# Weight quantisation ahead of a fused RWKV and SwiGLU layer: wide gate/up rows, down weights inside the pipeline's filling

## The edit

- A gate row and an up row lie side by side and are quantised as one 1024-wide row; the reciprocal scales go to PSUM (bank 3) and the squares to PSUM (banks 2 and 6). The maxima of the next row are taken between steps 4 and 5 of this one. There is one grid buffer, so step 6 of a row waits for GpSimd's products of the row before.
- The small loads, except the one of `c`, are issued by SP at row 1 instead of ahead of ScalarE's first square. The first tile's layer norm and shares are spread over rows 4 to 10.
- The projections use two PSUM banks instead of four.
- Each row of down weights is quantised as one 1408-wide row in one of the filling steps j = -5 to -2 of the second block; all of the rows' loops are unrolled.

```diff
+        gu_row = flat(h2)[:, 0:2 * H]
+        gu_grid = flat(hxl)
+        gu_sq = [bank[2][:, :], bank[6][:, :]]
+        gu_inv = bank[3][:, 0:NBW]
+        down_row = flat(h2)
+        down_sq = flat(sg).bitcast(BF16)
+        PR_BANK = (0, 1, 0, 1)
+        def round_row(k, raw, row, r, a, sq, grid, s):
+            if k == 1:
+                ins = nc.vector.tensor_reduce(a, raw.rearrange("p (g j) -> p g j", j=BLOCK), AX.X, ALU.max,
+                                              apply_absolute_value=True)
+            elif k == 2:
+                ins = nc.vector.tensor_scalar(r, a, TIE / 6.0, TINY, ALU.mult, ALU.max)
+            elif k == 3:
+                ins = nc.vector.reciprocal(r, r)
+            elif k == 4:
+                ins = nc.vector.tensor_tensor(to_pairs(row), plain(raw), plain_scale(r), ALU.mult)
+            elif k == 5:
+                ins = nc.vector.scalar_tensor_tensor(row, sq, C0, row, ALU.add, ALU.add)
+            else:
+                ins = nc.vector.scalar_tensor_tensor(grid, sq, C0, row, ALU.add, ALU.subtract)
+            ins.then_inc(s, 1)
...
     # first block, sync
-                    sp.wait_ge(pr_t, reg(sp, r * 4 + 4))
+                        if r > 0:
+                            sp.wait_ge(pr_t, r * 4)
...
     # first block, gpsimd
-                def down_scales(first, end):
...
+                def step(j):
+                    pool.wait_ge(wg_v, wg_done(j, 1))
+                    row_scales(pool, gu_blocks(j), wg_p, lambda k: pool_done(j, k))
+                    if j == 4:
+                        ln1_factors(pool, (0, 0))
+                    pool.wait_ge(wg_v, wg_done(j, 6))
+                    if j > 0:
+                        pool.wait_ge(wg_t, 2 * j)
+                    pool.wait_ge(wg_p, pool_done(j, 3))
+                    for part, scale in zip(gu_parts, (shi_w, slo_w)):
+                        nc.gpsimd.tensor_tensor(paired(part), paired(gu_grid), paired_scale(scale[:, gu_blocks(j)]), ALU.mult
+                                                ).then_inc(wg_p, 1)
...
     # first block, scalar
-                down_columns(KC // 2, KC)
-                act.wait_ge(mod_v, MOD_DONE + 5)
-                ln1_last(act, (0, 0))
-                for m in range(3):
-                    ln1_before(act, (0, 0), m)
-                for m in range(3):
-                    ln1_now(act, (0, 0), m)
+                    if r == 1:
+                        act.wait_ge(mod_v, MOD_DONE + 5)
+                        ln1_last(act, (0, 0))
+                        ln1_before(act, (0, 0), 0)
+                        ln1_before(act, (0, 0), 1)
+                    if r == 2:
+                        ln1_before(act, (0, 0), 2)
+                        ln1_now(act, (0, 0), 0)
+                    if r == 3:
+                        ln1_now(act, (0, 0), 1)
+                        ln1_now(act, (0, 0), 2)
...
     # first block, vector
+                    if j == 0:
+                        quantise_row(0, 1)
+                    for k in (2, 3, 4):
+                        quantise_row(j, k)
+                    if j < IC - 1:
+                        quantise_row(j + 1, 1)
+                    for k in (5, 6):
+                        quantise_row(j, k)
...
-                quantise_down(0, KC // 2)
-                ln1_stats(dve, (0, 0))
-                quantise_down(KC // 2, KC)
...
     # first block, tensor
                         for m in range(4):
+                            if 4 * r + m >= 2:
+                                pe.wait_ge(pr_v, 4 * r + m - 1)
                             pe.wait_ge(pr_in[m], r * 16 + 16)
...
     # second block; fills(g) holds for j = -5 to -2
     # gpsimd, after low_inputs
+                    if fills(g):
+                        r = j + 5
+                        pool.wait_ge(wd_v, wd_done(r, 1))
+                        row_scales(pool, DOWN, wd_p, lambda k: 3 * r + k)
     # scalar, after high_inputs and ahead of ln1_normal
+                    if fills(g):
+                        act.wait_ge(wd_v, wd_done(j + 5, 4))
+                        square(down_sq, down_row).then_inc(wd_s, 1)
     # scalar, at the end of a step
+                    if fills(g):
+                        r = j + 5
+                        for n in range(3):
+                            act.wait_ge(wd_t, r * 3 + (n + 1))
+                            a, z = 4 * n, min(4 * n + 4, IC)
+                            nc.scalar.copy(w_dn[:, :, a:z, r * P:(r + 1) * P].rearrange("p a i n -> p i a n"),
+                                           bank16[1 + n][:, 0:2 * (z - a) * P].rearrange("p (i a n) -> p i a n", a=2, n=P)
+                                           ).then_inc(wd_c, 1)
     # vector, after mix
+                    if fills(g):
+                        quantise_down(j + 5)
     # tensor, after ln1_transpose
+                    if fills(g):
+                        r = j + 5
+                        pe.wait_ge(wd_v, wd_done(r, 8))
+                        if r > 0:
+                            pe.wait_ge(wd_c, 3 * r)
+                        for part in range(3):
+                            transpose_h2(wd_t, part)
```

More of the change, by code:

```diff
@@ L110, in rwkv_swiglu_kernel @@
         ps_inv = [ps_t[:, n * NBH:(n + 1) * NBH] for n in range(3)]
-        small_in = sem("small_in")
+        c_in, small_in = sem("c_in"), sem("small_in")
         wmod_in = [sem(f"wmod_in{n}") for n in range(2)]
@@ L124, in rwkv_swiglu_kernel @@
         wg_c = sem("wg_c")
-        wd_in, wd_s, wd_v, wd_p, wd_t = (sem(n) for n in ("wd_in", "wd_s", "wd_v", "wd_p", "wd_t"))
+        wd_in = [sem(f"wd_in{n}") for n in range(2)]
+        wd_s, wd_v, wd_p, wd_t = (sem(n) for n in ("wd_s", "wd_v", "wd_p", "wd_t"))
         wd_c = sem("wd_c")
@@ L225, in runs, with fills @@
             return not isinstance(t, int) or 0 <= j < TILES
+        def fills(turn):
+            return -5 <= turn[1] < KC - 5
         def later(turn, n):
@@ L374, in scale_parts, with flat, row_scales @@
             nc.gpsimd.tensor_tensor(l_, n_, h_, ALU.subtract).then_inc(s, 1)
-        def times_scale(grid, nb, slot, hi, lo, s):
-            for part, scale in ((hi, shi), (lo, slo)):
-                nc.gpsimd.tensor_tensor(to_pairs(part), plain(grid), plain_scale(scale[:, slot, 0:nb]), ALU.mult).then_inc(s, 1)
+        def flat(v):
+            return v[:, :, :].rearrange("p a n -> p (a n)")
+        amax_w, inv_w, sneg_w, shi_w, slo_w = (flat(v) for v in (amax, inv, sneg, shi, slo))
+        def round_row(k, raw, row, r, a, sq, grid, s):
[13 more added lines that the diff above has]
+            ins.then_inc(s, 1)
+        def row_scales(eng, blocks, s, done):
+            n_, h_, l_ = sneg_w[:, blocks], shi_w[:, blocks], slo_w[:, blocks]
+            nc.gpsimd.tensor_scalar(n_, amax_w[:, blocks], -SW / 6.0, -SW * TINY, ALU.mult, ALU.min).then_inc(s, 1)
+            eng.wait_ge(s, done(1))
+            nc.gpsimd.tensor_copy(h_, n_).then_inc(s, 1)
+            eng.wait_ge(s, done(2))
+            nc.gpsimd.tensor_tensor(l_, n_, h_, ALU.subtract).then_inc(s, 1)
         def aggregate(eng, st, s, value):
@@ L405, in rwkv_swiglu_kernel @@
[L405 to L408, removed]
-        ROWS_DONE, MOD_DONE = 6, 15
[L410 to L440, removed]
+        NBW = 2 * NB
+        gu_src = [tab[:, 2 * n:2 * n + 2, :] for n in range(2)]
@@ new lines, in rwkv_swiglu_kernel, with gu_blocks @@
+        gu_row = flat(h2)[:, 0:2 * H]
+        gu_grid = flat(hxl)
+        gu_parts = [h2l[:, a, :, :].rearrange("p h n -> p (h n)")[:, 0:2 * H] for a in range(2)]
+        gu_sq = [bank[2][:, :], bank[6][:, :]]
+        gu_inv = bank[3][:, 0:NBW]
+        def gu_blocks(j):
+            return slice(NBW * (j % 2), NBW * (j % 2) + NBW)
+        x2_flat = flat(x2)
+        down_src = [h2T[:, :, :, :].rearrange("p a k c -> p (a k c)").bitcast(F32), x2_flat[:, H:H + I]]
+        down_row = flat(h2)
@@ new lines, in rwkv_swiglu_kernel, with each_row, mixer_row @@
+        down_parts = [h2l[:, a, :, :].rearrange("p h n -> p (h n)") for a in range(2)]
+        down_grid = down_parts[1]
+        down_sq = flat(sg).bitcast(BF16)
+        DOWN = slice(0, 2 * NBH)
+        MOD_BANK, AT_BANK = (0, 1, 0, 1, 0, 1), 7
+        PR_BANK = (0, 1, 0, 1)
+        SMALL = 6
+        ROWS_DONE, MOD_DONE = 6, 15
+        MIXED = MODS + 1
+        def each_row(step):
+            for j in range(IC):
+                step(j)
+        def mixer_row(j):
+            return j - MIXED if j >= MIXED else None
@@ L442, in row_tile, with wg_done, pool_done, wd_done @@
+        def wg_done(j, k, m=1):
+            if k == 1:
+                return max(8 * j - 3, 1)
+            if k < 5:
+                return 8 * j + k
+            return 8 * j + 2 * (k - 5) + (m + 6 if j < IC - 1 else m + 5)
+        def pool_done(j, k):
+            return 5 * j + k
+        def wd_done(r, k):
+            return 8 * r + k
         def row_tile(w, r):
```

(230 more changed lines are left out.)

22 lines of the change are left out of this document (11 added, 11 removed).

## What the kernel has to compute

```python
# x: (8, 1024, 512); H = 512, I = 1408, blocks of 16 along the last dimension
def fp4_quant_dequant(x):
    xb = x.reshape(..., x.shape[-1] // 16, 16)
    scale = maximum(max(abs(xb), -1) / 6.0, 1e-12)
    idx = searchsorted(_MID, abs(xb / scale))
    return (_GRID[idx] * sign(xb) * scale).reshape(x.shape)

def fp4_linear(x, w):
    return einsum('bsk,nk->bsn', fp4_quant_dequant(x), fp4_quant_dequant(w))

sa, ca, ga, sb, cb, gb = split6(silu(c) @ wmod)           # ga, gb kept at least 0.25 from zero
h = layernorm(x) * (1 + ca) + sa
x = x + ga * rwkv(h)        # k, v, r projections of time-mixed inputs, a scan over time, then Wo
h = layernorm(x) * (1 + cb) + sb
x = x + gb * fp4_linear(silu(fp4_linear(h, w_gate)) * fp4_linear(h, w_up), w_down)
```

## The kernel as it stood

| | before |
|---|---|
| profiled execution | 2347.34 us, span 2345.7 us |
| busy share of the span | PE 92%, DVE 90%, ACT 57%, POOL 55% |
| chain that ended last | PE 86% (L1118 60%, L1206 19%, L1134 7%) |
| PE busy in the first seven of 40 slices, in tenths | 4 4 2 3 7 9 9 |
| DVE busy in the same slices | 7 9 7 4 7 9 9 |

### One profiled run, no edit

One profiled execution on the slowest core, in us unless ns is written; L12 is line 12 of the kernel. 1 busy time (PEld: TensorE's weight loads), 2 busy tenths in 40 slices (PEclk: granted clock), 3 DMA queues, 4 the chain that ended last, 5 costly groups with the idle time before them and its releaser, 6 DMA issues.

```text
span 2345.7 us, 51740 instructions
## 1 busy us (share of the span) xinstructions
PE 2156.2 (92%) x14272; PEld 1403.3 (60%) x14272; DVE 2103.3 (90%) x3304; ACT 1335.4 (57%) x2790; POOL 1293.2 (55%) x1872
## 2 busy tenths in 40 slices
PE   4423799999999999999999999999999999999977
PEld 1313566666666666666666666666666666666643
DVE  7974799999999999999999999999999999999855
ACT  3546566656666566665566655665656666566211
POOL 6724555556555565555655556655566555565331
PEclk9656899999999999999999999999999999999998
DMA  6401022222223222322222222322222232222221
GB/s 175 167 2 44 25 51 62 62 68 58 53 62 80 58 51 52 80 62 62 48 55 77 66 57 52 72 61 63 62 48 73 56 63 62 69 57 47 53 48 43
DMA packets 302456, 146.93 MB, mean 63 GB/s; under 512 B 266928, under 2 KB 266928, under 8 KB 301112
## 3 DMA queue, kind: packets, MB, share of 16 engines
q1 hardware_dynamic: 295200, 143.01, 25.2%
q10 hardware_dynamic: 6944, 0.29, 0.2%
HBM read 63.47 MB, written 16.86 MB: 34 GB/s over the span
## 4 chain that ended last, share of the span: by engine, by line
PE 86%; DVE 2%; issue 2%; POOL 1%; ACT 1%; DMA 0%; SPq 0%; POOLq 0%; DVEq 0%; ACTq 0%
PE bank L1118 60%; PE bank L1206 19%; PE bank L1134 7%; PE bank L264 1%; DMA h2T<-h2l 0%; POOL rw L836 0%; ACT before L287 0%; DVE tq L353 0%; DVE h2l L360 0%; DVE amax L345 0%; POOL mixed L813 0%; ACT mixed L287 0%; DVE num L1089 0%; DVE h L351 0%; DVE nq L355 0%
## 5 line engine op out<-in xcount | busy, mean ns | idle before, releaser
L1118 PE MATMUL bank<-w_gu,xT 128*128 128x352 f16 x6144 | 929.6, 313 | 14.2 <-DMA xT<-hxl 10.6
L1118 PEld LDWEIGHTS bank<-w_gu,xT 128*128 128x128 f16 x6144 | 600.0, 98 | 343.0 <-DMA xT<-hxl 11.0
L1118 PE MATMUL bank<-mixed,w_pr 128*128 128x256 f16 x4608 | 515.5, 273 | 12.6 <-POOL mixed L813 12.4
L1118 PEld LDWEIGHTS bank<-mixed,w_pr 128*128 128x128 f16 x4608 | 450.7, 98 | 80.7 <-ACT mixed L894 12.8
L1206 PE MATMUL bank<-w_dn,h2T 128*128 128x512 f16 x2112 | 474.5, 384 | 24.2 <-DMA h2T<-h2l 19.1
L1206 PEld LDWEIGHTS bank<-w_dn,h2T 128*128 128x128 f16 x2112 | 207.4, 99 | 267.7 <-DMA h2T<-h2l 22.2
L901 ACT ACTIVATE sg<-bank 128x352 f32<-128x352 f32 x256 | 118.5, 463 | 322.0 <-PE bank L1118 321.1
L365 ACT ACTIVATE sq<-h 128x704 bf16<-128x704 f32 (+1 forms) x143 | 110.9, 776 | 320.1 <-DVE h L351 319.9
L388 POOL TENSOR_SCALAR st<-st 128x1 f32<-128x1 f32 x128 | 118.6, 926 | 302.8 <-DVE st L384 299.7
L287 ACT ACTIVATE before<-bank,a_before 128x128 f32<-128x128 f32 x768 | 274.6, 480 | 16.2 <-ACT before L280 12.8
L287 ACT ACTIVATE mixed<-bank,a_now 128x128 f32<-128x128 f32 x768 | 277.9, 550 | 0.0
(11 more groups left out here) (117 smaller groups left out, 3140.5 us busy)
## 6 DMA issues: line engine op xcount, KB each, us to landing
xa<-in_L_attn_x_dram SPq DMA_DIRECT2D x64, 256.0 KB, 2.7
x<-in_L_attn_x_dram SPq DMA_DIRECT2D x64, 256.0 KB, 2.8
out_dram<-x SPq DMA_DIRECT2D x64, 256.0 KB, 2.0
tab<-mod_dram SPq DMA_DIRECT2D x8, 1024.0 KB, 4.6
h2T<-h2l SPq DMA_TRANSPOSE x256, 2.7
x<-in_L_wmod_dram SPq DMA_DIRECT2D x3, 1024.0 KB, 5.1
mixed<-in_L_wmod_dram SPq DMA_DIRECT2D x3, 1024.0 KB, 6.1
mixed<-in_L_ffn_w_down_dram SPq DMA_DIRECT2D x4, 704.0 KB, 6.1
```

The source lines that it names most:

```text
L1118: last = nc.tensor.matmul(out, left[k][a], right[k][b], start=(k == 0 and i == 0), stop=(k == n - 1 and i == 2))
```

## Timing with the edit

Run time went down by 1.2%.

The changed kernel took 2317.72 us (median of 4 runs, 2316.61 to 2318.63) against 2345.04 us: ratio 0.9884, 95% interval [0.9867, 0.9901], 27.3 us less. The profiled execution took 2318.02 us, with a span of 2316.2 us.

The account below looks back on a forecast made before the run. Ahead of the main loop a chain through VectorE, not TensorE, was taken to bound the kernel. Block end -50, rows -7, filling +23 sum to -34 us: 2312 us, between 2296 and 2328.

Parts of the forecast that it names:

- The end of the first block loses about 50 us: Between last row and second block: 47 us of down weights and most of a 12.85 us wait go, 10 us remains.
- The filling grows by 23 us: Second block's filling: 46 us of moved VectorE work lengthens it by 23 us, some 6 us a step.
- The half: Filling: of 46 us moved, 23 us counted as growth; VectorE had 23 us idle in two windows.
- The rows gain 7 us: First block's gate and up rows: shorter row 0 wait and a wide product, less new-cycle costs, gain 7 us.
- its losing case: Filling takes the whole 46 us, rows' cycle costs 33 us: 29 us more, 2375 us; chance of slower 0.04.
- One wide product with the scales in PSUM replaces the 2.48 us pair beside GpSimd: In the rows: one 1024-wide VectorE operation replaces the 2.48 us pair; counted within the rows' 7 us.
- From the first gate-and-up product on nothing changes: Main loop, from 270.69 us before the change: TensorE is full and nothing of that part is changed.

## Looking back

### Why the prediction was right, and where its sum was off

The main cause: the down weights left a serial stretch between the last row and the second block and went into the filling, where about half of their work fell into time in which VectorE had been idle. With them alone moved back to the end of the first block, everything else as changed, the kernel took 2346.17 us, as before the change (ratio 1.0005), against 2317.72 us with the move. In that comparison the block ends 45.8 us earlier by the move and the filling pays 17.5 us back; the difference, 28.3 us, is as much as the whole gain over the kernel before.

The prediction was faster by 34 us, to 2312 us with a range of 2296 to 2328; measured were 27.3 us and 2317.72 us. That it came so near is in part luck: it was 14 us too hopeful of the rows, and most of that was made up by 1.5 us at the end of the block, 4.5 us in the filling and 3.2 us behind it. Point by point:

- *The end of the first block loses about 50 us: 47 us of down weights and most of the wait for the first tile's layer norm, less a tail of 10 us.* Right: from the last row to the second block it was 59.8 us and is 8.3 us, 51.5 us less.
- *The filling grows by 23 us, half of the moved 46 us.* Right in kind, a little high: VectorE's work there grew by 40.1 us and the filling by 18.5 us. The price is uneven, 4.5, 1.5, 9.5 and 3.0 us in the four steps. It is least in the second step, where VectorE had stood 9.6 us for TensorE ahead of its scan, and most in the third, where it had stood 3.8 us there. But the idle time alone does not set it: in the first step VectorE had stood 11.3 us, and 4.5 us were paid. The half was a guess from the idle time of two windows; it came near the size and does not tell in which step it is paid.
- *The rows gain 7 us.* Wrong in sign, and this is the mis-sized term: they end 6.7 us later (114.62 to 121.34 us), 14 us off. The prediction named the parts of a new cycle, the two projection banks among them, but gave it no term of its own in the 7 us; only its losing case had a price, 3 us on each of 11 rows. Up to row 6 the rows are well ahead (its step 2 comes at 52.17 instead of 63.47 us). Then the last four rows, from step 2 of row 7 on, take 48.1 us instead of 32.9 and lose it all. With two banks TensorE can transpose the third projection only when VectorE has emptied the first; the next projections are loaded only after the last transpose, and the next row's weights queue behind that 1 MB. VectorE takes that row's maxima ahead of its current row's rounding, so it stands: in these four rows 7.6 us for row weights (0.3 us before), 5.6 us for ScalarE's copies out of the two banks and 3.3 us for the last row's squares (neither before). With four banks, and the squares in SBUF to make room, the kernel took 2300.76 us, 17.0 us less; the pitch of these rows fell from 13.4 to 7.9 us, and the rows ended 9.3 us earlier than before the change, near the 7 us that were forecast. With only the row loads put ahead of the projection loads, and two banks, it gained 4.5 us.
- *One wide product with the scales in PSUM replaces the 2.48 us pair beside GpSimd.* Right, and it is the place that counts: 1.22 us with the scales in PSUM, 2.27 us with them in SBUF at the same width, and 2326.11 us for the whole kernel (one run). The Trainium skill, "SBUF — State Buffer", section "SBUF: two separate sides", says that a VectorE operation with two SBUF inputs and a GpSimd operation that reads SBUF exclude each other for the length of an instruction. The trace agrees: the product that started inside GpSimd's 1.91 us ended 1.07 us after it, and with one input in PSUM it took 1.22 us beside it.
- *From the first gate-and-up product on nothing changes.* Nearly: that part is 3.2 us shorter. The first group of 96 products took 16.25 us instead of 16.89, and in the drain at the end a group of 18 products with the down weights took 4.06 us instead of 6.90, at a granted clock of 1.00 instead of 0.58. No work of the change lies there, and why the clock stood otherwise was not tried.

That the gain equals the move doesn't make the other parts free of effect: their gains (some 11 us by row 6, the layer norm out of the serial part) and their loss in the last four rows about cancel in this kernel.

### What to carry to other kernels

Serial set-up work is worth moving under a pipeline's filling when the engine waits there: here 40.1 us of VectorE work cost 18.5 us, from 1.5 us in one step to 9.5 us in another. When buffers are taken away to make an operation cheaper, follow what their release triggers: two PSUM banks fewer tied a 1 MB load to VectorE's last step and cost 17.0 us, more than the cheaper rows had saved. Price each new wait at the transfer that it delays, not at the wait itself.

### What the runs showed of the hardware

- A VectorE product of 128x1024 with one input in PSUM took 1.22 us beside a GpSimd product, and 2.27 us with both inputs in SBUF; with both in SBUF and no GpSimd product beside it, 1.23 us. Even a 128x64 operation with one SBUF input, 0.23 us with its output in PSUM, took 1.42 us when it started inside GpSimd's product and wrote SBUF.
- In the drain the same group of 18 products ran at a granted clock of 0.58 before (6.90 us, mostly at 1.2 GHz) and of 1.00 after (4.06 us, at 2.4 GHz), in two kernels whose steady part is the same. The group of 15 products just ahead had it the other way round: 3.41 us at 1.00 before, 5.10 us at 0.67 after. Between the two groups TensorE was idle for 3.33 us before and 1.64 us after, and the slow group of 15 did not delay the next one; the slow group of 18 cost 2.8 us.
